# Attention probabilities split in SBUF and transposed by DMA, queries projected feature-major, and the normalised x transposed by DMA

**Profile.** How to read it: one execution, slowest core, us unless ns; L and a number is a source line. 1 busy time by engine, 2 the same in 40 slices (tenths; PEclk the granted TensorE clock), 3 DMA queues, 4 the chain that set the end, 5 groups by cost and what they waited for, 6 DMA issues and landing times.

```text
span 1863.7 us, 36516 instructions
## 1 busy us (share of the span) xinstructions
PE 1698.5 (91%) x12288; PEld 1038.3 (56%) x12288; DVE 1369.6 (73%) x3093; ACT 961.7 (52%) x1894; POOL 396.5 (21%) x354
## 2 busy tenths in 40 slices
PE   4647899999999999999999999999999999999988
PEld 2434555555565555556555555655555556555543
DVE  7767677777777777777777787778777777777763
ACT  3447555545555555555555555555555555555540
POOL 3114322212212211221221222122212221221100
PEclk9768999999999999999999999999999999999989
DMA  9000111110001111000111110011111001110000
GB/s 385 28 34 1 35 46 45 45 45 34 34 23 45 45 45 45 34 25 32 45 45 45 40 39 25 31 45 45 45 45 45 34 23 34 45 45 23 24 23 23
DMA packets 21087, 83.59 MB, mean 45 GB/s; under 512 B 2496, under 2 KB 2624, under 8 KB 19392
## 3 DMA queue, kind: packets, MB, share of 16 engines
q1 hardware_dynamic: 21056, 83.18, 12.2%
HBM read 66.40 MB, written 16.78 MB: 45 GB/s over the span
## 4 chain that ended last, share of the span: by engine, by line
PE 65%; DVE 18%; issue 9%; ACT 6%; POOL 2%; DVEq 0%; POOLq 0%; ACTq 0%
PE lin L409 47%; PE turn L391 5%; DVE x_in L674 4%; PE probs_t L520 4%; PE scores L503 2%; ACT wkv_raw L1078 2%; DVE score_max L691 2%; PE pv L536 2%; ACT qt L1055 2%; PE turn L400 1%; DVE wkv_raw L712 1%; DVE kv_max L752 1%; DVE kv L750 1%; DVE o_sum L724 1%; DVE amax L589 1%
## 5 line engine op out<-in xcount | busy, mean ns | idle before, releaser
L1078 ACT ACTIVATE wkv_raw<-scores,exp_bias,exp_scale 128x128 f32<-128x128 f32 x1024 | 384.8, 456 | 205.3 <-DVE exp_bias L696 203.2
L409 PE MATMUL lin<-wo_space,wkv_raw 128*128 128x512 f16 x1536 | 402.9, 398 | 2.6 <-DVE b_space L855 2.6
L1066 ACT ACTIVATE wkv_raw<-probs_t 128x512 f16<-128x512 f32 x256 | 152.3, 595 | 372.9 <-PE probs_t L520 372.9
L409 PE MATMUL lin<-wq_space,xt_h 128*128 128x512 f16 x1024 | 309.4, 384 | 13.8 <-DVE wq_space L608 13.8
L409 PEld LDWEIGHTS lin<-wo_space,wkv_raw 128*128 128x128 f16 x1536 | 146.7, 102 | 135.4 <-issue 24.2
L409 PE MATMUL lin<-wq_space,xt_l 128*128 128x512 f16 x512 | 196.5, 384 | 0.0
L409 PE MATMUL lin<-b_space 128*128 128x512 f16 x768 | 191.6, 381 | 1.4 <-DVE b_space L681 1.4
L409 PE MATMUL lin<-a_space,wkv_raw 128*128 128x512 f16 x768 | 189.4, 379 | 0.0
L691 DVE TENSOR_REDUCE score_max<-scores 128x4 f32<-128x512 f32 x256 | 174.7, 682 | 19.5 <-PE scores L503 19.2
L712 DVE TENSOR_TENSOR wkv_raw<-probs_t,wkv_raw 128x512 f16<-128x512 f32 x256 | 175.7, 686 | 9.3 <-ACT wkv_raw L1066 4.5
L1228 POOL TENSOR_TENSOR rstd<-var_eps,minus_half 128x1 f32<-128x1 f32 x64 | 36.0, 562 | 667.2 <-DVE var_eps L670 667.2
(11 more groups left out here) (131 smaller groups left out, 2971.2 us busy)
## 6 DMA issues: line engine op xcount, KB each, us to landing
x_in<-x SPq DMA_DIRECT2D x32, 512.0 KB, 3.2
ctx_raw<-ctx_t SPq DMA_DIRECT2D x32, 512.0 KB, 3.2
wq_space<-x SPq DMA_DIRECT2D x31, 512.0 KB, 3.2
out<-wo_space SPq DMA_DIRECT2D x31, 512.0 KB, 2.6
wq_space<-wq SPq DMA_DIRECT2D x4, 1024.0 KB, 10.2
wo_space<-wo SPq DMA_DIRECT2D x4, 1024.0 KB, 20.1
wkv_raw<-wkv SPq DMA_DIRECT2D x1, 2048.0 KB, 18.5
a_space<-a SPq DMA_DIRECT2D x2, 1024.0 KB, 20.8
```

The costliest lines, as they stand in the source:

```text
L409: m = pe.matmul(lin[b][:, :], lhs[:, k, :], rhs[:, block, :], start=(k == 0 and n == 0), stop=(k == last and n == 2))
L1066: act.activation(pt_h[:, :], probs_t[:, :], ACT.Copy).then_inc(pt_hi, 1)
L1078: e = act.activation(probs[:, g % 2, head], scores[g % 2][:, head], ACT.Exp, bias=exp_bias[:, g % 2, j:j + 1], scale=exp_scale[:, 0:1])
```

**Starting point.**

| | value |
|---|---|
| time, median of 3 runs | 1854.0 us (1853.85 to 1854.93) |
| profiled execution | 1865.5 us, its span 1863.7 us |
| TensorE matmul busy | 1698.5 us, 91% |
| TensorE weight load busy | 1038.3 us, 56% |
| VectorE busy | 1369.6 us, 73% |
| ScalarE busy | 961.7 us, 52% |
| GpSimd busy | 396.5 us, 21% |
| mean granted TensorE clock | 0.956 of full |
| DMA queue of the kernel | 83.18 MB, packets take 12.2% of 16 engines' span |

**Computes.**

```python
x = x + xattn(layernorm(x), ctx, ctx)          # x: 32 tiles of 128 tokens, 1024 features
#   Q = q @ Wq + bq (32 heads of 32); K, V = ctx @ Wk + bk, ctx @ Wv + bv (8 heads of 32)
#   w = softmax(Q K^T / sqrt(32)) inside each tile; y = (w V) @ Wo + bo; 4 query heads share a K/V head
x = x + ffn(layernorm(x))
#   z = x @ A^T (64 experts x rank 8); route = top 16 of 64 (x @ Wr^T @ keys^T), softmax
#   out = (z * gate) @ B^T * 2
```

**Patch.**

- Probabilities: ScalarE writes the high part and GpSimd the low part in SBUF, both token-major; two DMA transposes for each head group (16 in an iteration), issued by SyncE, put them into double-buffered `pt_h`, `pt_l`. TensorE takes the product with the values two slots after the scores, with three narrow products a head in place of two, all summed in PSUM, and the results have two banks.
- Queries: the projection is computed feature-major, with the weight as stationary operand and 128 columns of x as moving operand: 24 products and one bias product for each of eight blocks of 128 features, in place of 48 products of 512 columns. The parts are stacked by 24 SBUF-to-SBUF DMAs in an iteration; the 32 transposes on TensorE and their four evictions go.
- The normalised x is split in SBUF (ScalarE, GpSimd) and transposed by two DMAs; its eight TensorE transposes go.
- ScalarE takes over `ctx_h` from GpSimd. The steps at which the other transposes run are moved; in the last iterations the order is changed in the same way.

```diff
-TURNS = ((("O0", "c"), ("X0", "d"), ("R", "d"), ("S", "d"), ("q0", "a"), ("q2", "a"), ("x1", "n"), ("q3", "a")),
-         (("O1", "c"), ("X1", "d"), ("r", "d"), ("z", "d"), ("q1", "a"), ("m", "a"), ("x0", "n"), ("k", "a")))
-HIGH_FIRST = ("O0", "O1", "X0", "X1", "z", "x0", "x1")
+TURNS = ((("X0", "d"), ("O0", "c"), ("R", "d"), ("S", "d"), ("k", "a")),
+         (("X1", "d"), ("O1", "c"), ("r", "d"), ("z", "d"), ("m", "a")))
+HIGH_FIRST = ("O0", "O1", "X0", "X1", "z")
+QROWS = 33
+LATE = 2
 STEPS = 56
 SLOT = STEPS // KV_HEADS
-TURN_AT = {8: "O0", 9: "O1", 12: "X0", 13: "X1", 15: "R", 17: "r", 19: "S", 26: "z", 36: "q0", 38: "q1", 40: "m", 41: "q2",
-           45: "x0", 47: "x1", 50: "k", 53: "q3"}
-TAIL_STEPS = {1: range(48, 52), 2: range(52, 56), 3: range(16, 20), 4: range(20, 24), 5: range(40, 44), 6: range(44, 48),
+TURN_AT = {10: "X0", 11: "X1", 13: "O0", 14: "O1", 16: "R", 18: "r", 20: "S", 27: "z", 40: "m", 50: "k"}
...
-        q_biased = sb("q_biased", [P, 2, HALF])
-        q_stack = sb("q_stack", [P, HEADS, STACK], F16)
-        qt = sb("qt", [STACK, HEADS, P], F16)
+        xn = sb("xn", [P, 2, HALF])
+        xn_h, xn_l = (xn[:, n, :].bitcast(F16) for n in range(2))
+        qf_h, qf_l = (sb(f"qf_{p}", [P, KV_HEADS, P], F16) for p in "hl")
+        qt = sb("qt", [STACK, GROUP, KV_HEADS, P], F16)
+        bq_copies = qt[0:QROWS, :, :, :].rearrange("p j g t -> p (j g t)")[:, 0:2 * D].bitcast(F32)
+        bq_high = qt[0:QROWS, :, :, :].rearrange("p j g t -> p (j g t)")[:, 2 * D:3 * D]
...
-        pt_h, pt_l = (wkv_raw[:, 7, n * P * GROUP // 2:(n + 1) * P * GROUP // 2].bitcast(F16) for n in range(2))
-        inv_sum = sb("inv_sum", [P, GROUP])
+        p_h, p_l = (wkv_raw[:, n, :].bitcast(F16).rearrange("p (b t) -> p b t", b=2) for n in (2, 6))
+        pt_h, pt_l = (sb(f"pt_{p}", [P, 2, GROUP, P], F16) for p in "hl")
+        inv_sum = sb("inv_sum", [P, 2, GROUP])
...
-        probs_t = bank("probs_t")
-        pv = bank("pv")
-        pv_heads = pv[:, 0:GROUP * VROW].rearrange("p (h d) -> p h d", h=GROUP)
+        pv = [bank(f"pv{n}") for n in range(2)]
+        pv_heads = [pv[n][:, 0:GROUP * (DH + 1)].rearrange("p (h d) -> p h d", h=GROUP) for n in range(2)]
...
+            def turn_probs(on, g):
+                if "b" not in on:
+                    return
+                n, par = 8 * on["b"] + g, g % 2
+                sp.wait_ge(p_hi, n + 1)
+                sp.sem_inc(sync_at, 1)
+                sp.wait_ge(p_lo, n + 1)
+                sp.sem_inc(sync_at, 1)
+                if g > 1 or not isinstance(on["b"], int) or on["b"] > 0:
+                    sp.wait_ge(pv_ready, n - 1)
+                    sp.sem_inc(sync_at, 1)
+                for src, dst in ((p_h, pt_h), (p_l, pt_l)):
+                    sp.dma_start_transpose(dst[:, par, :, :], src[:, par, :]).then_inc(pt_turned[par], 16)
+            def stack_queries(i, on, h):
+                sp.wait_ge(q_hi, 2 * on["a"] + h + 1)
+                sp.sem_inc(sync_at, 1)
+                sp.wait_ge(*emptied(i, f"Q{h}"))
+                sp.sem_inc(sync_at, 1)
+                if not isinstance(i, int) or i > 0:
+                    sp.wait_ge(s_ready, 8 * on["a"] - 4 + 4 * h)
+                sp.sem_inc(sync_at, 1)
+                groups = slice(4 * h, 4 * h + 4)
+                for slot, src in enumerate((qf_h, qf_l, qf_h)):
+                    for j in range(GROUP):
+                        sp.dma_start(qt[DH * slot:DH * (slot + 1), j, groups, :], src[DH * j:DH * (j + 1), groups, :]).then_inc(
+                            q_stacked[h], 16)
...
+                turn_probs(on, 0)
+                turn_probs(on, 1)
+                turn_probs(on, 2)
+                if "a" in on:
+                    stack_queries(i, on, 0)
+                turn_probs(on, 3)
+                turn_probs(on, 4)
+                if "n" in on:
+                    sp.wait_ge(xn_hi, on["n"] + 1)
+                    sp.sem_inc(sync_at, 1)
+                    sp.wait_ge(xn_lo, on["n"] + 1)
+                    sp.sem_inc(sync_at, 1)
+                    if "a" in on:
+                        b, use = lin_at(i, "Q1")
+                        sp.wait_ge(lin_ready[b], use + 1)
+                    sp.sem_inc(sync_at, 1)
+                    sp.dma_start_transpose(xt_h[:, :, :], xn_h).then_inc(xt_turned, 16)
+                    sp.dma_start_transpose(xt_l[:, :, :], xn_l).then_inc(xt_turned, 16)
+                turn_probs(on, 5)
+                if "n" in on:
+                    if not isinstance(i, int) or i + 2 < TILES:
+                        sp.dma_start(x_in[:, :], x[i + 2]).then_inc(x_loaded, 16)
+                if "d" in on and not in_tail(i):
+                    store(i, on)
+                turn_probs(on, 6)
...
+                if "a" in on:
+                    stack_queries(i, on, 1)
+                turn_probs(on, 7)
...
+            def project_query(i, h, k):
+                b, use = lin_at(i, f"Q{h}")
+                if k == 0:
+                    pe.wait_ge(lin_free[b], use)
+                e, second = divmod(k, 2)
+                dst = lin[b][:, e * P:(e + 1) * P]
+                if not second:
+                    pe.matmul(dst, bq_hl[:, (4 * h + e) * P:(4 * h + e + 1) * P], ones_row[:, :], start=True, stop=False)
+                for n in range(4 * second, 4 * second + 4):
+                    for p, (w, t) in enumerate(((high[WQ], xt_h), (low[WQ], xt_h), (high[WQ], xt_l))):
+                        m = pe.matmul(dst, w[:, KT * h + n, e * P:(e + 1) * P], t[:, n, :], start=False, stop=(n == KT - 1 and p == 2))
+                if k == KT - 1:
+                    m.then_inc(lin_ready[b], 1)
             def linear_step(i, on, step):
                 unit, k = divmod(step, KT)
                 if unit in (0, 1) and "a" in on:
                     if step == 0:
-                        pe.wait_ge(*turned(i - 1, "x0"))
-                        pe.wait_ge(*turned(i - 1, "x1"))
+                        pe.wait_ge(xt_turned, 32 * on["a"] + 32)
                     if at(i, 0):
-                        pe.wait_ge(w_lo[WQ], step + 1)
-                    project(i, f"Q{unit}", xt_h, xt_l, high[WQ], low[WQ], k, KT - 1, step)
+                        if step == 0:
+                            pe.wait_ge(bq_ready, 1)
+                        pe.wait_ge(w_lo[WQ], KT * unit + (4 if k == 0 else 8))
+                    project_query(i, unit, k)
...
+                    m = pe.matmul(scores[g % 2][:, j * P:(j + 1) * P], qt[:, j, g, :], kt[:, g, :], start=True, stop=True)
                 m.then_inc(s_ready, 1)
-            def head_before(on, g):
-                if g:
-                    return 8 * on["b"] + g - 1 if "b" in on else None
-                return 8 * on["c"] + 7 if "c" in on else None
-            def turn_probs(on, g):
-                n = head_before(on, g)
+            def times_values(on, g):
+                n, head = head_behind(on, g)
                 if n is None:
                     return
-                pe.wait_ge(exp_done, n + 1)
-                pe.wait_ge(pt_lo, n)
-                for j in range(GROUP):
-                    t = pe.transpose(probs_t[:, j * P:(j + 1) * P], probs[:, (g - 1) % 2, j * P:(j + 1) * P], ident[:, :])
-                t.then_inc(pt_ready, 1)
-            def times_values(on, g):
-                n = head_before(on, g)
-                if n is None:
-                    return
-                head = (g - 1) % 8
+                par = g % 2
                 if head == 0:
                     pe.wait_ge(v_hi, on["b"] + 1)
                     pe.wait_ge(v_lo, on["b"] + 1)
-                pe.wait_ge(pt_lo, n + 1)
-                pe.wait_ge(o_done, n)
+                pe.wait_ge(pt_turned[par], pairs_behind(on, g))
+                pe.wait_ge(o_done, positive(n - 1))
                 for j in range(GROUP):
-                    one = slice(j * P, (j + 1) * P)
-                    pe.matmul(pv_heads[:, j, 0:2 * DH + 1], pt_h[:, one], v_parts[:, head, 0:2 * DH + 1], start=True, stop=False)
-                    m = pe.matmul(pv_heads[:, j, 0:DH + 1], pt_l[:, one], v_parts[:, head, 0:DH + 1], start=False, stop=True)
+                    dst = pv_heads[par][:, j, :]
+                    pe.matmul(dst[:, 0:DH + 1], pt_h[:, par, j, :], v_parts[:, head, 0:DH + 1], start=True, stop=False)
+                    pe.matmul(dst[:, 0:DH], pt_h[:, par, j, :], v_parts[:, head, DH + 1:2 * DH + 1], start=False, stop=False)
+                    m = pe.matmul(dst[:, 0:DH + 1], pt_l[:, par, j, :], v_parts[:, head, 0:DH + 1], start=False, stop=True)
                 m.then_inc(pv_ready, 1)
...
-                        turn_probs(on, step // SLOT)
                     if step in TURN_AT:
                         turn_step(i, on, TURN_AT[step])
-                    if step % SLOT == SLOT // 2 + 1:
+                    if step % SLOT == 1:
...
-            def count_before(on, g):
-                if g:
```

(172 more changed lines are left out.)

160 lines of the change are left out of this document (64 added, 96 removed).

**Effect.** Run time went up by 9.5%.

| | before | after |
|---|---|---|
| time, median of 4 runs | 1853.9 us | 2027.8 us |
| ratio, 95% interval | 1 | 1.0947 (1.0925 to 1.0969) |
| span of the profiled execution | 1863.7 us | 2026.6 us |

What follows compares the result with a forecast made beforehand. The prediction took TensorE to bound the steady state, busy 384 to 385 of each 400 us. Net -4.6 us over 32 iterations, about -147 us, plus 20 us given back: 1854 - 147 + 20 = 1727 us, range 1685 to 1865.

Steps and rivals of the forecast that it cites:

- TensorE loses 4.6 us of work an iteration: TensorE per iteration: 6.2 us of transposes removed, +0.8 for narrower query products, +0.8 for values products; net -4.6 us.
- The saved work is saved time, less 20 us: Whole kernel: TensorE's saving over 32 iterations, about 147 us, shortens the time, with about 20 us given back.
- The way to the other side: SyncE's queue: at 3.5 us a transpose, 18 take 63 us an iteration, kernel near 2100 us; slower given 0.29.
- GpSimd near 20 of 50 us: GpSimd per iteration: gets eight subtractions like the 1.19 us one and ends near 20 of 50 us.
- VectorE 9 us less, and not the bound: VectorE: loses the 0.686 us split of each head group and one reduction, some 9 us an iteration; isn't the bound.
- The fill: Start of the kernel: shares about 20 us given back with the tail and products waiting for a late DMA.

**Why the prediction was wrong.**

The forecast was 1727 us (1685 to 1865), faster; the kernel took 2027.8 us, 174 us more than the 1853.9 us before.

**Main cause.** SyncE became a serial stage of the loop. It issues 18 DMA transposes of 1.2 us and 24 query copies of 0.6 us in every iteration, strictly in order, and two things stand in the wrong place there: twelve copies (7.5 us) ahead of the two transposes of a tile's last probabilities, for which products already wait, and the output's store behind other transfers. TensorE waits 5.8 us an iteration for these two transposes; VectorE waits 4.9 us for the store. With the copies left out (every tile used the first tile's queries) and the store issued earlier, and all transposes kept, the kernel took 1842.3 us in one run: copies and late store together, with the waits that hang on them, cost 186 us, more than the whole loss. Without leaving out any work, three moves in the order (the copies behind the next tile's first transposes, the store earlier, the attention output's evictions ahead of the query's) brought it to 1869.5 us, 158 us less. So nearly all of the loss against the kernel before is order. The distance to the forecast is not: 1869.5 us is still 142 us above 1727.

Step by step:

- *TensorE loses 4.6 us of work an iteration (6.2 removed, 1.6 added).* Right in size. Its busy time went from 51.9 to 48.0 us an iteration, 3.9 less, with about 1.2 us taken back by the half clock after each long wait; in the kernel with the three moves it is 47.4 us, 4.5 less. At full clock a 128-column product with its own weight load takes 0.67/12 = 0.056 us, as forecast.
- *The saved work is saved time, less 20 us.* This is the step that failed. Idle time of TensorE rose from 2.2 to 10.5 us an iteration: 5.8 for the transposes, 2.0 at the router product, 1.7 at the transposes of the gated z, 0.95 for a bank of the output projection. The last three are handovers between TensorE, ScalarE and VectorE, none of them among TensorE's waits before; that the moved steps and evictions opened them is likely, but shown for the router product alone, whose wait went when the evictions ahead of it changed places. Removing 3.9 us of work and adding 8.3 us of idle time makes +4.4 us an iteration, +123 us. The forecast had taken from a busy share of 0.96 that TensorE alone sets the period and would do so with less work, and hadn't placed the new DMAs in time. The step fails without the waits for transposes too: in the kernel with the three moves TensorE is idle 5.7 us an iteration, 3.5 more than before, so of 4.5 us of saved work 1.0 is saved time.
- *The way to the other side: a transpose costs 3.5 us of its queue.* The danger was seen on the right engine, but priced on the wrong instruction. The 3.5 us for a transpose were an assumption, nearly three times too high: a transpose holds SyncE for 1.19 to 1.27 us and lands 2.4 us after issue. The copies, which the forecast counted without a price, take 24 × 0.62 = 15 us an iteration with their gaps. SyncE isn't full with both (16 × 1.23 + 2 × 1.3 + 15 + 1.7 for the other four DMAs, 39 of 58 us), so a sum of its load doesn't give the loss: it comes from what stands ahead of what.
- *GpSimd near 20 of 50 us; VectorE 9 us less, and not the bound.* Right as load: GpSimd is busy 121 of 400 us, 17.7 us an iteration, and VectorE's work fell from 41.0 to 33.8 us an iteration, 7.2 less. But VectorE's waits pass on: it is in the path from scores to the last probabilities.
- *The fill.* Twenty microseconds were given for the fill, the tail and late DMAs; the start alone took 37. The first transposes of x stand behind the loads of the later weights, and TensorE's first projection begins at 47.0 us for 24.2. Issuing those loads behind them started it at 29.2 us and gave 15 us in one run (2012.8 us).

The waits covered for each other, which is why single changes misled. The store alone gave nothing (2028.9 us); the last two transposes put ahead of the copies cost 30 us (2057.7): the next tile's first two then stood behind the copies, TensorE's waits stayed at 10.5 us an iteration in all, and its busy time rose by 1.1 us, at least in part at the lower clock; the two together gave 76 us (1951.9). The copies left out with the store late gave only 58 us (1970.1), with the store early 186.

The Trainium skill bears on the copies. "DMA: Bandwidth & Descriptors", section "Issuing engines are not separate DMA queues", says that issuing from several engines only saves the sequencer's time, and that this is usually small relative to the DMA itself. Here it wasn't small: a copy of 32 KB held SyncE 0.59 us and landed after 1.9 us, and what stood ahead of the last transposes was this issue time, twelve times in a row.

Not settled: whether issue from a second engine would be better (not tried), and how the 32 us that the start keeps over the kernel before divide beyond the late first transpose. The 1.7 and 0.95 us waits were still there in the kernel with the three moves (1.7 and 0.7) and weren't tested by themselves, nor was the 2.2 us wait for VectorE's sum of the router's parts that took the place of the one at the router product.

**What to carry to other kernels.**

When work moves from a busy engine to DMA, write the issuing engine's program as a timeline of one iteration: for each DMA the time its input is ready, its issue time, and its reader. Place bulk copies whose readers come late behind the transfers that something waits for next, and look where a copy's source is needed again. Where two waits lie on one loop, test them together before ruling either out. And work taken from the busiest engine is saved time only as far as the others hand over earlier: here, in the best order tried, 3.5 of 4.5 us came back as idle time.

**What the runs showed of the hardware.**

The 5.7 us wait cost TensorE more than its length. Busy time and granted clock around it, three stretches of one iteration (the clock is the third number from the end):

```profile
874.70:880.20 5.50, 0.00 (x0) 0.00 (x0) 2.79 (x5) 1.70 (x5) 1.69 (x2) 0.68 0.32 72
880.70:883.30 2.60, 2.60 (x30) 2.60 (x27) 1.54 (x4) 1.03 (x3) 0.00 (x0) 0.50 0.96 259
883.90:887.50 3.60, 3.60 (x59) 3.58 (x58) 1.38 (x2) 1.20 (x2) 2.92 (x2) 1.00 0.00 1
```

and two pieces of the chain of waits in it:

```profile
880.95 2.56 PE lin L504 x24
...
884.05 0.67 PE lin L504 x12
```

The clock falls to 0.50 of full, the lower level of 1.2 GHz, during the wait and stays there for the first 2.6 us of products after it: 24 of them take 0.107 us each where the later ones take 0.056. That is 1.2 us an iteration, an estimated 34 us over 28 iterations from these rows. In the run with moved copies, store and evictions, whose longest wait is 2.7 us, the mean clock was 0.98 again. The Trainium skill, "TensorE: Matmul & The Clock Gate", Part 1, gives 106.7 and 55.6 ns start to start for 128 columns at the two levels; by these rows, the trace agrees.

One DMA issue of SyncE took, in the same steady stretch, 0.37 us for the store of 512 KB, 0.59 for a 32 KB copy between partitions of SBUF, and 1.19 to 1.27 for a transpose of 128x512 float16; at the start, behind 8 MB of weight loads issued from 6.5 us on, the first transpose held SyncE for 19.2 us:

```profile
21.99 19.23 SPq L441 DMA_TRANSPOSE xt_h<-xn  x1
```

A tiny instruction of VectorE lasted as long as a large one of GpSimd beside it: VectorE's scaling of the score maxima (128x4) took 1.94 us beside GpSimd's 2.35 us subtraction (917.27 to 919.62 us) and ended 0.02 us after it. Between 400 and 1600 us this came back in all 20 iterations, with 1.30 us for the slot beside GpSimd's other large subtraction (2.31 us) and 1.93 to 1.95 us for this one, each ending 0.02 or 0.03 us after GpSimd's; the 124 other instances took 0.23 us. What holds VectorE there isn't shown.

```profile
917.27 2.35 POOL L1342 TENSOR_TENSOR ctx_l<-ctx_raw,ctx_h 128x1024 fp32r<-128x1024 f32 x1 [0.56 <-ACT ctx_h L1225]
917.70 1.94 DVE L775 TENSOR_SCALAR exp_bias<-score_max,exp_scale 128x4 f32<-128x4 f32 x1
```
